# Attention weights and context passed already turned, in a two-layer block of cross-attention and feed-forward

**Profiler page.** How to read it: one execution, slowest core, us unless ns; L and a number is a source line. 1 busy time by engine, 2 the same in 40 slices (tenths; PEclk the granted TensorE clock), 3 DMA queues, 4 the chain that set the end, 5 groups by cost and what they waited for, 6 DMA issues and landing times. The chain is left out here.

```text
span 1221.9 us, 23065 instructions
## 1 busy us (share of the span) xinstructions
PE 1145.5 (94%) x7139; PEld 1013.5 (83%) x7139; DVE 879.5 (72%) x2761; ACT 704.2 (58%) x1989; POOL 642.4 (53%) x659
## 2 busy tenths in 40 slices
PE   5769999989997999999999899999999988999998
PEld 4558887878886888888888798998989977889987
DVE  5789999999997767434332357576686878787857
ACT  4678978978986443222222277666565654556542
POOL 4689988988997531000000006776579676224430
PEclk9899999999999999999999999999999999999999
DMA  5756655655655305981000004343344355314434
GB/s 172 227 136 157 164 139 139 163 142 143 156 154 132 96 2 163 324 241 69 0 1 1 10 10 148 124 125 123 105 135 135 121 165 202 96 57 118 126 113 165
DMA packets 146599, 152.62 MB, mean 125 GB/s; under 512 B 23625, under 2 KB 134738, under 8 KB 146098
## 3 DMA queue, kind: packets, MB, share of 16 engines
q1 hardware_dynamic: 143074, 141.86, 40.7%
q0 software_dynamic: 3408, 9.34, 2.1%
HBM read 54.65 MB, written 46.18 MB: 83 GB/s over the span
## 5 line engine op out<-in xcount | busy, mean ns | idle before, releaser
L97 PE MATMUL bank<-wvo_hi,pc_hi_a 128*128 128x256 f32 x512 | 143.9, 281 | 5.5 <-DVE pc_lo_a L1210 5.4
L1620 ACT ACTIVATE act_g_f<-bank 128x512 f32<-128x512 f32 x64 | 38.2, 598 | 191.4 <-PE bank L99 191.4
L1681 DVE TENSOR_TENSOR hid_f<-act_g_f,bank 128x512 f32<-128x512 f32 x64 | 44.0, 687 | 143.1 <-ACT act_g_f L1620 143.1
L99 PE MATMUL bank<-wvo_hi,pc_lo_a 128*128 128x256 f32 x512 | 143.7, 281 | 0.0
L98 PE MATMUL bank<-wvo_lo,pc_hi_a 128*128 128x256 f32 x512 | 143.3, 280 | 0.0
L139 POOL TENSOR_TENSOR rstd<-mv,half 128x4 f32<-128x4 f32 x12 | 12.2, 1019 | 248.6 <-DVE mv L134 248.6
L783 ACT ACTIVATE probs_a<-bank,nbias_a,roots_a 128x128 f32<-128x128 f32 x256 | 113.7, 466 | 0.0
L97 PEld LDWEIGHTS bank<-wvo_hi,pc_hi_a 128*128 128x128 f32 x512 | 96.6, 189 | 13.8 <-DVE pc_lo_a L1210 8.3
L935 POOL TENSOR_TENSOR roots_a<-ss_a,half 128x8 f32<-128x8 f32 (+1 forms) x65 | 105.5, 1623 | 0.6 <-DVE ss_a L867 0.3
L1150 ACT ACTIVATE probs_a<-probs_a,nmin_a 128x128 f32<-128x128 f32 x256 | 99.6, 392 | 5.7 <-DVE nmin_a L1194 5.3
L708 PEld LDWEIGHTS bank<-k_turned_a,q_a 128*128 128x128 f32 x512 | 64.2, 193 | 45.9 <-issue 28.9
(11 more groups left out here) (307 smaller groups left out, 3952.4 us busy)
## 6 DMA issues: line engine op xcount, KB each, us to landing
rows_in<-blank_f SPq DMA_DIRECT2D x8, 2193.0 KB, 20.9
q_turned_a<-q_blocks_a SPq DMA_DIRECT2D x128, 128.0 KB, 2.6
k_turned_a<-k_blocks_a SPq DMA_DIRECT2D x128, 128.0 KB, 2.6
turned_a<-blocks_a SPq DMA_DIRECT2D x128, 128.0 KB, 2.6
staged<-blocks_a SPq DMA_DIRECT2D x32, 512.0 KB, 2.6
turned_a<-staged SPq DMA_DIRECT2D x128, 128.0 KB, 2.9
xs_raw_f<-rows_in SPq DMA_DIRECT2D x39, 129.0 KB
y_tok_f<-rows_out SPq DMA_DIRECT2D x4, 1024.0 KB, 10.1
```

Source lines behind the costliest of these rows:

```text
L97: nc.tensor.matmul(out, w[0], x[0], start=start, stop=False)
L99: return nc.tensor.matmul(out, w[1], x[0], start=False, stop=stop)
L1681: nc.vector.tensor_tensor(hid[:, i % 2, :], act_g[:, i % 2, :], u_bank[i % 2][:, :], ALU.mult).then_inc(sem("up_read"), 1)
```

**Starting point.**

- time, median of 3 (lowest, highest): 1223.5 us (1221.21, 1226.05)
- the profiled execution, its own time: 1223.63 us
- its span in the trace: 1221.9 us
- TensorE (PE) busy: 1145.5 us, 94%
- VectorE (DVE) busy: 879.5 us, 72%
- ScalarE (ACT) busy: 704.2 us, 58%
- GpSimd (POOL) busy: 642.4 us, 53%

**Task.**

```python
def _L0_xattn_ref(hidden_states, encoder_hidden_states, Wq, Wk, Wv, Wo, gq, gk):
    q = (hidden_states @ Wq).reshape(B, Sq, H, D)
    k = (encoder_hidden_states @ Wk).reshape(B, Skv, H, D)
    v = (encoder_hidden_states @ Wv).reshape(B, Skv, H, D)
    q = rmsnorm(q, gq)
    k = rmsnorm(k, gk)
    attn = jax.nn.softmax(jnp.einsum('bqhd,bkhd->bhqk', q, k) * scale, axis=-1)
    out = jnp.einsum('bhqk,bkhd->bqhd', attn, v)
    return out.reshape(B, Sq, H * D) @ Wo
...
def _L1_xattn_ref(text_hidden, vision_tokens, vision_mask, Wq, Wk, Wv, Wo):
    # q: 16 heads; k, v: 8 heads, repeated; masked softmax; @ Wo
...
# x (16, 128, 256), ctx_1024 (16, 128, 128), weights f32, inner width 16 heads x 128
x = x + jnp.tanh(g_xattn[0]) * _L0_xattn_ref(_layernorm(x), ctx_1024, ...)
x = x + jnp.tanh(g_ffn[0]) * _L0_ffn_ref(_layernorm(x), ...)
x = x + jnp.tanh(g_xattn[1]) * _L1_xattn_ref(_layernorm(x), ctx_1024, mask_BxS2_bf1, ...)
x = x + jnp.tanh(g_ffn[1]) * _L1_ffn_ref(_layernorm(x), ...)
```

**Patch.** The weights Wv of the first layer and Wq, Wk, Wv of the second, and the context by channel, are handed to the kernel already turned by the host. All steps that turn them on TensorE are gone, with their ScalarE copies out of PSUM; in the first layer the steps `CT` remain as the split of the loaded context, out of SBUF. In the second layer the factor that was applied in the copy of Wk is applied in the split of the products. The turned context of the second layer is loaded at that layer's start, 1 MB in front of the two mask loads, where an untouched one was loaded in the feed-forward before. `UM0` to `UM2` come ahead of the norm's last steps, `UM3` to `UM5` up to the first projection, and `UM6` and `UM7` between `Q0` and `Q2`.

```diff
-        self.v, self.k, self.o = at("v_early", [P, SKV * P], 0), at("k_early", [P, SKV * P], SKV * P), at("o_early", [P, H, D], 2 * SKV * P)
-        self.k_space = offset + 4 * SKV * P
-        self.ctx = at("ctx_early", [P, B, P], 2 * SKV * P + H * D)
-        self.loaded = {n: core.sem(f"{n}_early_loaded") for n in "vkocq"}
+        self.v, self.k, self.o = at("v_early", [P, SKV, P], 0), at("k_early", [P, SKV, P], SKV * P), at("o_early", [P, H, D], 2 * SKV * P)
+        self.q = [at("q_early0", [P, H, P], 2 * SKV * P + H * D)]
+        self.loaded = {n: core.sem(f"{n}_early_loaded") for n in "vkoq"}
...
     def load(self, sp):
         a = self.a
-        sp.dma_start(self.v[:, :], a["L1_xattn_Wv"]).then_inc(self.loaded["v"], 16)
-        sp.dma_start(self.k[:, :], a["L1_xattn_Wk"]).then_inc(self.loaded["k"], 16)
-        sp.dma_start(self.ctx[:, :, :], a["ctx_1024"].rearrange("b s c -> s b c")).then_inc(self.loaded["c"], 16)
+        sp.dma_start(self.v[:, :, :], a["L1_xattn_Wv_turned"]).then_inc(self.loaded["v"], 16)
+        sp.dma_start(self.k[:, :, :], a["L1_xattn_Wk_turned"]).then_inc(self.loaded["k"], 16)
+        self.load_queries(sp, 0)
         sp.dma_start(self.o[:, :, :], a["L1_xattn_Wo"].rearrange("(h d) e -> d h e", d=P)).then_inc(self.loaded["o"], 16)
...
+    def load_queries(self, sp, k):
+        sp.dma_start(self.q[k][:, :, :], self.a["L1_xattn_Wq_turned"][:, :, k * P:(k + 1) * P]).then_inc(self.loaded["q"], 16)
...
+        sp.dma_start(self.w["ctx_t"][:, :], a["ctx_by_channel"].rearrange("c b s -> c (b s)")).then_inc(self.loaded_c, 16)
         sp.dma_start(self.maskrow[:, :], a["mask_BxS2_bf1"].rearrange("b s -> (b s)").partition_broadcast(P)).then_inc(self.loaded_m, 16)
...
     def early_made(self, engine):
 
         engine.wait_ge(self.products_split, self.early_products)
-        engine.wait_ge(self.copied, self.early_copies)
+        engine.wait_ge(self.loaded_c, 16)
...
         if name == "UO":
             if i == 0:
                 pe.wait_ge(self.early.loaded["o"], 16)
-            if i % 4 == 0:
-                self.made(pe, ("UV", i // 4))
+                pe.wait_ge(self.early.loaded["v"], 16)
             for h in (2 * i, 2 * i + 1):
-                last = nc.tensor.matmul(out[:, h % 2 * D:(h % 2 + 1) * D], self.v_t[:, h * SKV // H, :], self.early.o[:, h, :], start=True, stop=True)
+                last = nc.tensor.matmul(out[:, h % 2 * D:(h % 2 + 1) * D], self.early.v[:, h * SKV // H, :], self.early.o[:, h, :], start=True, stop=True)
         elif name == "UM":
-            if i % 4 == 0:
-                self.made(pe, ("UK", i // 4))
-            self.made(pe, ("UQ", i))
+            if i == 0:
+                pe.wait_ge(self.early.loaded["k"], 16)
+                pe.wait_ge(self.early.loaded["q"], 32)
             for a in range(4):
-                h, k = divmod(4 * i + a, KD)
-                last = nc.tensor.matmul(out[:, a * P:(a + 1) * P], self.q_t[:, (h + H // 2) % H, k, :], self.k_t[:, h * SKV // H, :], start=True, stop=True)
-        else:
-            if i == 0:
-                pe.wait_ge(self.early.loaded[{"UV": "v", "UK": "k", "UC": "c", "UQ": "q"}[name]], 32 if name == "UQ" else 16)
-            for a in range(4):
-                n = 4 * i + a
-                if name == "UQ":
-                    source = self.early.q[n % KD][:, n // KD * P:(n // KD + 1) * P]
-                elif name == "UC":
-                    source = self.early.ctx[:, n, :]
-                else:
-                    source = (self.early.v if name == "UV" else self.early.k)[:, n * P:(n + 1) * P]
-                last = nc.tensor.transpose(out[:, a * P:(a + 1) * P], source, core.ident[:, :])
+                k, h = a // 2, 2 * i + a % 2
+                last = nc.tensor.matmul(out[:, a * P:(a + 1) * P], self.early.q[k][:, h, :], self.early.k[:, h * SKV // H, :], start=True, stop=True)
         last.then_inc(self.filled, 1)
...
-        if name in self.RELEASED:
-            target, source = self.product(name, i, 0, bank)
-            nc.scalar.activation(target, source, ACT.Copy).then_inc(self.products_hi, 1)
-            return
-        if name == "UQ":
-            first = (2 * i + H // 2) % H
-            target = self.q_t[:, first:first + 2, :, :].rearrange("p h k c -> p (h k c)")
-        elif name == "UC":
-            target = self.w["ctx_t"][:, i * N:(i + 1) * N]
-        else:
-            target = flat((self.v_t if name == "UV" else self.k_t)[:, 4 * i:4 * i + 4, :])
-        nc.scalar.activation(target, bank[:, :], ACT.Copy, scale=-float(P) ** -0.5 if name == "UK" else 1.0).then_inc(self.copied, 1)
+        target, source = self.product(name, i, 0, bank)
+        nc.scalar.activation(target, source, ACT.Copy, scale=self.SCALE if name == "UM" else 1.0).then_inc(self.products_hi, 1)
...
+            if name == "UM":
+                nc.vector.scalar_tensor_tensor(out=lo, in0=source, scalar=self.SCALE, in1=f32(hi), op0=ALU.mult, op1=ALU.subtract).then_inc(self.products_split, 1)
...
     prepare = """
-        LNA0 UK0 UK1 UV0 UV1 UC0 UC1 LB0 LB1 LB2 LB3 UC2 UC3 UQ0 UQ1 X0 UQ2 X1 UQ3 MB0
-        UM0 UQ4 UM1 UQ5 UM2 UQ6 UM3 Q0 UQ7 UM4 Q1 UM5 Q2 Q3 Q4"""
-    lead = {-2: "UM6 CM0", -1: "UM7 CN0", 0: "UO0", 1: "UO1", 2: "UO2", 3: "UO3 UO4", 4: "UO5 UO6", 5: "UO7"}
+        LNA0 UM0 UM1 UM2 LB0 LB1 LB2 LB3 UM3 X0 UM4 X1 UM5 MB0 Q0 UM6 Q1 UM7 Q2 Q3 Q4"""
+    lead = {-2: "CM0", -1: "CN0", 0: "UO0", 1: "UO1", 2: "UO2", 3: "UO3 UO4", 4: "UO5 UO6", 5: "UO7"}
     norm = {0: "LA0", 1: "LA1", 2: "LA2", 3: "LA3", 4: "LM0", 5: "LB0", 6: "LB1", 7: "LB2", 8: "LB3"}
...
     opening = "LNA0 CT0 CT1 WK0 K0 WQ0 LNB0 X0 X1 Kc0 Kr0"
-    lead = {-7: "VT0 WK1", -6: "VT1 WQ1 GN0", -5: "VT2", -4: "VT3", -2: "WQ2 WK2", 1: "CN0", 2: "CN1 WK3", 3: "WQ3", 10: "GT0"}
+    lead = {-7: "WK1", -6: "WQ1 GN0", -2: "WQ2 WK2", 1: "CN0", 2: "CN1 WK3", 3: "WQ3", 10: "GT0"}
...
-                sp.dma_start(ctx_raw[:, :, :], ctx_dram[g * GB:(g + 1) * GB].rearrange("b s c -> s b c")).then_inc(sem("ctx_loaded"), 16)
+                sp.dma_start(ctx_raw[:, :, :], a["ctx_by_channel"][:, g * GB:(g + 1) * GB, :]).then_inc(sem("ctx_loaded"), 16)
...
-            sp.dma_start(w["v_raw"][:, :], a["L0_xattn_Wv"]).then_inc(sem("wv_loaded"), 16)
+            sp.dma_start(w["v_t"][:, :, :], a["L0_xattn_Wv_turned"]).then_inc(sem("wv_loaded"), 16)
...
-                elif name == "VT":
+                elif name == "VO":
                     if i == 0:
                         pe.wait_ge(sem("wv_loaded"), 16)
-                    if i >= 2:
-                        pe.wait_ge(sem("vt_copied"), i - 1)
-                    for t in range(4):
-                        last = nc.tensor.transpose(bank[:, t * P:(t + 1) * P], w["v_raw"][:, (4 * i + t) * P:(4 * i + t + 1) * P], core.ident[:, :])
-                elif name == "VO":
-                    if i == 0:
-                        pe.wait_ge(sem("vt_copied"), 4)
                     if i % 2 == 0:
                         pe.wait_ge(sem(f"wo_loaded{i // 2}"), 16)
...
-                elif name == "CT":
-                    if n == 0 and i == 0:
-                        pe.wait_ge(sem("ident_made"), 1)
-                    if i == 0:
-                        pe.wait_ge(sem("ctx_loaded"), n * 16 + 16)
-                    for t in range(2):
-                        last = nc.tensor.transpose(bank[:, t * P:(t + 1) * P], ctx_raw[:, 2 * i + t, :], core.ident[:, :])
                 elif name == "K":
...
-                    act.wait_ge(filled["CT"], 2 * n + i + 1)
-                    nc.scalar.activation(flat(ct[0][:, 2 * i:2 * i + 2, :]), bank[:, 0:2 * P], ACT.Copy).then_inc(sem("ct_hi_ready"), 1)
+                    if i == 0:
+                        act.wait_ge(sem("ctx_loaded"), n * 16 + 16)
+                    if n:
+                        act.wait_ge(filled["K"], n * H - 2 + 2 * i)
+                    nc.scalar.activation(flat(ct[0][:, 2 * i:2 * i + 2, :]), flat(ctx_raw[:, 2 * i:2 * i + 2, :]), ACT.Copy).then_inc(sem("ct_hi_ready"), 1)
...
-                elif name == "VT":
-                    act.wait_ge(filled["VT"], i + 1)
-                    nc.scalar.activation(flat(w["v_t"][:, 4 * i:4 * i + 4, :]), bank[:, :], ACT.Copy).then_inc(sem("vt_copied"), 1)
...
-                    hi, lo = (flat(v[:, 2 * i:2 * i + 2, :]) for v in ct)
-                    nc.vector.tensor_tensor(lo, bank[:, 0:2 * P], f32(hi), ALU.subtract).then_inc(sem("ct_split"), 1)
+                    hi, lo, raw = (flat(v[:, 2 * i:2 * i + 2, :]) for v in (*ct, ctx_raw))
+                    nc.vector.tensor_tensor(lo, raw, f32(hi), ALU.subtract).then_inc(sem("ct_split"), 1)
...
-        early.load_queries(sp, xt_space)
+        early.place_queries(xt_space[1])
+        early.load_queries(sp, 1)
...
+    laid = dict(inputs)
+    laid["ctx_by_channel"] = np.asarray(inputs["ctx_1024"]).transpose(2, 0, 1)
+    laid["L0_xattn_Wv_turned"] = np.asarray(inputs["L0_xattn_Wv"]).reshape(P, H, P).transpose(2, 1, 0)
```

(67 more changed lines are left out.)

**Outcome.** New time over old: 0.9935, so faster.

| | before | changed |
|---|---|---|
| median of 4 (lowest, highest) | 1223.33 us (1221.21, 1226.05) | 1213.94 us (1211.82, 1215.36) |
| the profiled execution | 1223.63 us | 1215.36 us |
| its span | 1221.9 us | 1213.6 us |
| first layer: from the start to the opening of the second on TensorE | 698.03 us | 693.48 us |
| second layer: opening to the first projection | 12.39 us | 10.85 us |

The ratio is 0.9935 with an interval of 0.9914 to 0.9956: 9.4 us less by the medians.

The account below looks back on a forecast made before the run. The prediction took the second attention to be bound by TensorE from its first step. About 4 us there and 2.5 us in the first layer made 1223.5 - 4 - 2.5 = 1217.0 us, between 1211.0 and 1222.0.

Parts of the forecast that it names:

- The second layer is bound by TensorE: Second attention, from its first step: the chain was said to run on TensorE without a gap.
- 8.6 us go with its transposes: Second attention's opening: 40 transposes at 6.00 us and 24 at about 2.6 us leave TensorE, about 8.6 us together.
- The sum: Whole kernel: 1223.5 - 4 - 2.5 = 1217.0 us, 4 us from the second layer, 2.5 us from the first.
- The norm ends last and gives half of it back: Second layer's opening: low parts delay the norm, TensorE idles 2 to 3 us, first projection near 708.7 instead of 710.42.
- Two products left where a bank of transposes and four products stood: Second layer, behind the first projection: 0.44 + 2 x 0.89 = 2.2 us less on TensorE.
- Wv at the head of the first layer, 2 us: First layer's head: transposes of Wv and a 2.05 us wait for their copy go; 2 us counted, later steps pacing.
- The context's transposes in steady work, under 1 us: First layer, steady work: removing the context's transposes was counted as a gain of under 1 us.
- The masks behind 1 MB of context would hold VectorE: Second attention's start: context ahead of masks holds VectorE's mask step, low parts and first scores; 1230 us, slower 0.09.

**Why the prediction was right, and where one of its terms was not.**

The main cause of the measured 9.4 us (1223.33 to 1213.94 us, ratio 0.9935 [0.9914, 0.9956]) is in both layers, about half and half. The second layer lost 64 transposes in front of or among its first projections, and the units of its attention ran 3.84 us earlier, counted from its opening, the layer's first instruction on TensorE; with the change made in the first layer alone they ran 0.3 us later than before, and the kernel took 1217.87 us (before, in the same comparison: 1222.54 us). The first layer brought the opening forward from 698.03 to 693.48 us: some 2 us by Wv, which is no longer turned at the head of the layer, and 2.2 us at two of its group borders, where a transpose finds its bank of PSUM (the memory that TensorE writes to) already free.

- **The second layer is bound by TensorE: right; that 8.6 us go with its transposes: too much.** In the kernel before, TensorE was busy for 12.38 of the 12.39 us up to the first projection, and the lead earned by the change stayed at 3.84 to 3.87 us through the whole attention. But the 8.6 us took the first 40 transposes at the 6.00 us that they measured, and the granted clock was 0.75 there. At the settled 0.11 us all 64 come to an estimated 7.0 us. The rest, some 1.6 us, was the price of the low clock and did not go with them: the opening products that now stand there ran at a granted clock of 0.69. The sum was not worked out from the 8.6 us, so this miss did not reach it.
- **The norm ends last and gives half of it back: right.** The forecast had the first projection 10.7 us behind the opening and TensorE idle for 2 to 3 us; measured were 10.85 and 2.53 us. The cause named, low parts ahead of the norm on VectorE, was only part of it: with the norm moved ahead of two of them, no wait for the norm was left in an opening whose clock was low for even longer, and the projection came 0.7 to 0.9 us earlier. The low parts wait for the opening products, and these ran in part at half clock: 32 matmul instructions took 5.44 us, against 3.81 us in the one opening that stayed at full clock.
- **Two products left where a bank of transposes and four products stood: right**, the lead of 3.84 us less the 1.54 us won up to the first projection is 2.3 us, against the 2.2 us forecast.
- **Wv at the head of the first layer, 2 us: right in size.** The work removed was read too small: 1.05 us of TensorE and 0.60 us of ScalarE are one of the four steps that turned Wv, and the four took 2.85 and 2.40 us. Turned on the chip again, it took back 1.4 to 2.6 us of the lead (one trace against four), and the 2 us wait for its copy was there again (2.18 us). It was not all lost behind GpSimd and the transfers.
- **The context's transposes in steady work, under 1 us: wrong, by a mechanism that the forecast did not look at.** Measured by the lead, that is how much earlier a unit of the first attention (64 in all, 16 to a group) starts than in the kernel before, were 2.2 us between units 19 and 51, and TensorE's time is not what gave it. A kernel without those transposes, but with their places kept in the rotation of three PSUM banks, gained nothing there (4.35 us ahead at unit 19, 4.25 us at unit 51), while six traces with the new rotation gained 2.1 to 2.2 us. Each turned block of the context took a turn in that rotation, which decided whose bank the tokens' second transpose got: the last query's, still being squared by ScalarE, a wait of 0.93 us at each of the two borders. The rest of a border's 1.1 us, some 0.3 us net, comes in the units ahead of it. There VectorE's split of the context as it lies (not turned) took 1.24 us in the kernel before, beside a GpSimd operation that had started just ahead of it, and 0.42 us in the changed one; with the old rotation the long split is back (1.26 us). That this split is the 0.3 us is not shown.
- **The masks behind 1 MB of context would hold VectorE: it did not happen.** The mask step ran at 704.88 us in the changed kernel, with no wait recorded ahead of it, and by then the first projection had begun (704.33 us).

The sum was 4 us for the second layer and 2.5 us for the first, 6.5 us in all. The first layer gave 4.55 us in the trace of the changed kernel, and most of what the forecast lacked there is the borders' 2.2 us, for which it had counted under 1 us. That the 6.5 us lie near the measured time is in part luck: by the marks inside the traces the parts come to some 8 us (head of the first layer 1.2 and 2.6 us in the two profiles whose first norm took as long as before, borders 2.2, second layer 3.8 to 4.1), between the 9.4 us and the 6.0 us (1220.97 to 1215.0 us) that two comparisons of the whole kernel showed.

**What to carry to other kernels.**

When a step leaves a rotation of buffers, list for each remaining step whose release it now waits for, before and after: here a wait of that kind, and not the time of the removed work, gave 2.2 us. Taking work from the engine that is bound at a stage's opening pays only down to the next chain, here a norm of some 7 us from the opening to the first token transpose; order the other engines' queues so that this chain comes first (here 0.7 us or more at the first projection, not shown at the end). And where whole executions scatter by more than the effect, compare marks inside the traces: those of the second layer repeated to 0.2 us.

**What the runs showed of the hardware.**

A GpSimd operation held VectorE up while both worked on SBUF. The four normalising steps at the start took 3.54 us while a GpSimd split ran among them, and 1.38 us where the split started 1.26 us behind the first of them instead of 0.39 us: it waits for a step of ScalarE, which started at 8.85 instead of 8.01 us, after a wait of 0.80 us for its weights. The timeline of the kernel before, then of the changed one with the second layer's norm moved ahead, which leaves this part as it is in the changed kernel:

```profile
8.76 3.54 DVE L149 TENSOR_SCALAR xn_a<-x_sb,mv,rstd 128x256 f32<-128x256 f32 x4
...
9.15 2.36 POOL L953 TENSOR_TENSOR wq_lo<-wq_raw,wq_hi 128x1024 fp32r<-128x1024 f32 x1 [0.42 <-ACT wq_hi L750]
```

```profile
8.72 1.38 DVE L149 TENSOR_SCALAR xn_a<-x_sb,mv,rstd 128x256 f32<-128x256 f32 x4
...
9.98 2.35 POOL L910 TENSOR_TENSOR wq_lo<-wq_raw,wq_hi 128x1024 fp32r<-128x1024 f32 x1 [1.30 <-ACT wq_hi L710]
```

The norm lost 2.16 us to an operation of 2.36 us, so a later load made an earlier start of the tokens' transposes (10.34 instead of 12.36 us). The Trainium skill, "SBUF — State Buffer", section "SBUF: two separate sides", calls the port pair that the two share an exclusive lock between a GpSimd operation and a VectorE operation that runs in a two-port mode or has two SBUF inputs: whichever starts first holds it for the whole instruction, and the other blocks. The trace agrees in the size of the loss, which is nearly the whole of GpSimd's operation; whether these VectorE steps are of one of the two kinds, no row here shows.

TensorE's clock after the same idle time was not the same. In all eight profiles the engine stood idle for 3.1 to 3.3 us at the barrier ahead of the second layer; in the six with the changed second layer the same 32 opening matmul instructions then took 3.81 us at a granted clock of 1.00 once, 5.16 to 5.44 us four times and 6.55 us once, at a clock that stood at 0.50 (1.2 GHz) for part of it (a mean of 0.69 where it took 5.44 us, 0.56 where it took 6.55 us).
